# Two buffers for the high and low parts of q and k, two for the turned x, and another order of projections in an attention kernel

## The chip, the cores and the metric

The kernel runs on one core of a Trainium2 chip. The metric is the device time of one execution in microseconds (us). The engines are TensorE (PE for its matmuls, PEld for its weight loads), VectorE (DVE), ScalarE (ACT), GpSimd (POOL) and SyncE (SP), which issues the transfers.

## The reference

A layer of a transformer in float32, for 8 sequences of 512 tokens with 128 features: attention with rotary embedding and a causal mask on the normalised input, then a mixture of a shared and 8 routed experts. The change touches the attention alone.

```
x = x + attn(layernorm(x), Wq, bq, Wkv, bkv, Wo, bo)
x = x + ffn(layernorm(x), ...)          # shared expert + one of 8 by argmax

# attn: 16 heads of 64
q = x @ Wq + bq
kv = x @ Wkv + bkv
k, v = split(kv)
q, k = rope(q), rope(k)                 # per head, halves of 32
scores = einsum('bhqd,bhkd->bhqk', q, k) / sqrt(64)
scores = where(causal, scores, -inf)
out = einsum('bhqk,bhkd->bhqd', softmax(scores), v)
return out @ Wo + bo
```

## The kernel before

The five engines run programs of their own, written out by hand, which meet at semaphores; each engine does its instructions in the order written. Attention goes over 8 batches (one sequence each). A batch has 4 groups (`hg` 0 to 3; the text calls them first, second, third and fourth group) of 4 heads, and a group has 12 steps `t`: 4 heads by 3 units of query blocks. Unit 0 holds query tiles 0 and 1, unit 1 tile 2, unit 2 tile 3, with the keys that the causal mask leaves.

The steps are a pipeline. In step `n` TensorE turns the probabilities of unit `n+1` (`turn_p`, L918), makes the scores of unit `n+3` (`scores`, L906, and the mask, L909), does a piece of the next group's preparation (a chunk), and multiplies unit `n` with V (`values`, L932). VectorE takes the row maxima of unit `n+3` (L653) and the low part of the turned probabilities of `n+1` (`pt_low`, L659). ScalarE makes the exponentials of unit `n+2` (`exp`, L484) and the high part of the turned probabilities of `n+1` (`pt_high`, L492). The scores run three steps ahead, so those of the next group's head 0 are due in step 9, of heads 1 to 3 in steps 0, 3 and 6 of that group.

`SLOT_OF` (L49) says in which step each chunk stands; all engines that serve it use the same step. QB and QA are the two halves of q, KA and KB of k, V01 and V23 of V, all projected for a later group: QB, V01 and V23 for the next one (`g+1`), KA, KB and QA for the one after (`g+2`). OT0 and OT1 turn the normalised output, WO projects it (half of it a step earlier), BACK turns the sum back for the residual, LN2 turns the second norm's rows, LNT turns the next batch's normalised x, and LG is the router. A chunk goes into one of two PSUM banks, and waits until the chunk two before it was read (`bank_read`).

q and k take a long way to the scores. For group G = g+1, during group g:

- ScalarE adds the bias to k's halves (L463) and to q's first half (L469). GpSimd multiplies them with the rotary tables (`k_products` L370, `q_first` L377), VectorE does it for q's second half (L612, step 0). GpSimd adds the products (`rotate`, L385): `rot`.
- ScalarE copies the rounded high part of k and of q into `halves` (`high`, L456), in step 2 for k and step 4 for q. GpSimd writes the low part (`k_low` L390, `q_low` L395).
- When both low parts are written SyncE moves them head by head into `stack` (`stack_head`, L281 and L285): 4 transfers of 192 KB for each head, 16 for a group. The scores read the stack; it has one buffer for each head, so a transfer also waits for the previous group's scores of that head.
- `halves` has one buffer. `high` waits until all four heads of the group before were stacked (`stacked[h] >= 64 * G`, L455).

GpSimd's list for a group (`group_work`, L398) is: rotate q, low part of k, in second groups the norm of the next batch's rows (`norm_rows`), low part of q, in second groups the second norm (`norm2_rows`), first products of q, products of k, rotate k. The norm of x is applied to the next batch in a second group, turned in the third (LNT, step 6), and the result `xt_hi`, `xt_lo` has one buffer, which is overwritten after the last projection from the old one.

The raw weights lie in a tile of their own, `w_raw`, and are split into high and low parts at the start.

## Time and profile before

| | |
|---|---|
| time, median of 3 runs | 1139.05 us (1132.92 to 1139.93) |
| the profiled execution, its time | 1135.83 us |
| its span, first to last instruction | 1134.0 us |
| mean granted TensorE clock | 0.94 |
| TensorE matmuls busy | 949.8 us, 84% |
| VectorE, ScalarE, GpSimd busy | 826.1, 762.5, 722.9 us |
| DMA, mean | 120 GB/s |

Busy time is the time that an engine has an instruction running; the ends of matmuls are modelled, so a busy TensorE is not one at its peak. A wait is named by what ended it. PEclk is the clock granted to TensorE as a share of 2.4 GHz; it is either 0.5 (1.2 GHz) or 1, and a row gives the mean of its stretch.

### The profile page before, as it was taken

The page shows a single profiled execution, that of the slowest core. Times are in us where ns is not written, and L with a number is a line of the kernel's source. Part 1 is how long each engine was busy: PE and PEld are TensorE (multiplying, and loading weights), DVE is VectorE, ACT ScalarE, POOL GpSimd, SP SyncE. Part 2 cuts the span into 40 slices and gives each one's busy share as a digit, 9 for nine tenths or more (in the row PEclk, how much of TensorE's full clock was granted, in tenths as well). Part 3 has the DMA queues.
Part 4 walks back from the last instruction along what each step waited for, and adds up shares of the span by engine and source line. Part 5 has one row for each costly group of instructions (what it writes and reads, how often), then busy time and mean ns, then how long its engine had stood idle before and what let it go on. Part 6 is the DMA issues. An engine that isn't in the chain of part 4 may idle for free. (4 is left out here: it accounts for less than half of the span.)

```text
span 1134.0 us, 25932 instructions
## 1 busy us (share of the span) xinstructions
PE 949.8 (84%) x9149; PEld 734.8 (65%) x9149; DVE 826.1 (73%) x1735; ACT 762.5 (67%) x1932; POOL 722.9 (64%) x451
## 2 busy tenths in 40 slices
PE   3578998888898989889898989898986588879995
PEld 1456766666676766667666767666664466558884
DVE  5767888778787867776786878787876677636663
ACT  4467887778688868777786888787874356524442
POOL 3458667667776676585677767756740286746664
PEclk9689999999899989998998999999998599879998
DMA  6785555666565555556665655566660344212220
GB/s 231 154 161 131 114 112 121 149 140 142 126 142 118 113 131 116 126 125 139 130 145 116 149 115 114 131 129 139 142 152 19 139 148 123 79 44 61 70 62 13
DMA packets 71694, 136.38 MB, mean 120 GB/s; under 512 B 13168, under 2 KB 32502, under 8 KB 71312
## 3 DMA queue, kind: packets, MB, share of 16 engines
q1 hardware_dynamic: 68048, 128.39, 50.3%
q0 software_dynamic: 3520, 6.32, 1.9%
q8 instruction: 77, 1.26, 0.5%
q14 instruction: 49, 0.40, 0.1%
HBM read 20.85 MB, written 11.70 MB: 29 GB/s over the span
## 5 line engine op out<-in xcount | busy, mean ns | idle before, releaser
L653 DVE TENSOR_REDUCE negmax<-ps_s 128x1 f32<-128x128 f32 (+3 forms) x512 | 236.9, 483 | 146.6 <-PE ps_s L909 144.8
L906 PE MATMUL ps_s<-stack 128*128 128x128 f32 (+3 forms) x1024 | 265.8, 362 | 67.8 <-DMA stack<-halves 56.8
L484 ACT ACTIVATE probs<-ps_s,negmax 128x128 f32<-128x128 f32 (+3 forms) x512 | 270.0, 533 | 63.8 <-DVE negmax L653 62.5
L659 DVE TENSOR_TENSOR pt_lo<-ps_pt,pt_hi 128x384 f16<-128x384 f32 (+1 forms) x384 | 228.6, 595 | 42.0 <-ACT pt_hi L492 42.0
L918 PE MATMUL ps_pt<-ident,probs 128*128 128x128 f32 x1280 | 222.5, 289 | 25.2 <-ACT probs L484 24.0
L492 ACT CAST pt_hi<-ps_pt 128x384 f16<-128x384 f32 (+1 forms) x384 | 198.9, 518 | 2.3 <-PE ps_pt L918 1.9
L906 PEld LDWEIGHTS ps_s<-stack 128*128 128x128 f32 x1024 | 149.9, 198 | 76.7 <-DMA stack<-halves 65.5
L370 POOL TENSOR_TENSOR prod<-k_half,rope 128x1024 f32<-128x1024 f32 x64 | 151.6, 2387 | 70.7 <-ACT k_half L463 70.6
L932 PEld LDWEIGHTS ps_o<-v_parts,pt_hi 128*128 128x128 f16 x2560 | 147.8, 99 | 75.0 <-DVE pt_lo L659 26.4
L932 PE MATMUL ps_o<-v_parts,pt_hi 128*128 128x64 f16 x2560 | 166.5, 194 | 13.4 <-DVE pt_lo L659 13.1
L385 POOL TENSOR_TENSOR rot<-prod 128x1024 f32<-128x1024 f32 x62 | 147.0, 2387 | 20.9 <-DVE prod L612 16.1
L918 PEld LDWEIGHTS ps_pt<-ident,probs 128*128 128x128 f32 x1280 | 137.4, 144 | 33.1 <-ACT probs L484 30.6
L932 PE MATMUL ps_o<-v_parts,pt_lo 128*128 128x64 f16 x1280 | 154.5, 194 | 0.0
L377 POOL TENSOR_TENSOR prod<-qa_half,rope 128x1024 f32<-128x1024 f32 x30 | 70.6, 2352 | 102.1 <-ACT qa_half L469 102.1
L932 PEld LDWEIGHTS ps_o<-v_parts,pt_lo 128*128 128x128 f16 x1280 | 117.3, 99 | 0.0
L484 ACT ACTIVATION_READ_ACCUMULATOR probs<-ps_s,negmax 128x1 f32 x512 | 105.6, 206 | 0.0
L463 ACT ACTIVATE k_half<-ps_m,bqk_s 128x512 f32<-128x512 f32 x64 | 44.6, 697 | 87.2 <-PE ps_m L816 87.2
L395 POOL TENSOR_TENSOR halves<-rot,halves 128x1024 fp32r<-128x1024 f32 x31 | 73.3, 2365 | 40.9 <-ACT halves L456 40.9
L909 PE MATMUL ps_s<-causal,ident_b 128*128 128x128 bf16 x512 | 97.7, 232 | 0.0
L390 POOL TENSOR_TENSOR halves<-rot,halves 128x1024 fp32r<-128x1024 f32 x31 | 73.3, 2364 | 23.7 <-ACT halves L456 23.7
L909 PEld LDWEIGHTS ps_s<-causal,ident_b 128*128 128x128 bf16 x512 | 40.4, 100 | 62.6 <-issue 56.6
L456 ACT CAST halves<-rot 128x1024 fp32r<-128x1024 f32 x64 | 66.9, 1045 | 12.3 <-DMA stack<-halves 11.1
(185 smaller groups left out, 1992.6 us busy)
## 6 DMA issues: line engine op xcount, KB each, us to landing
stack<-halves SPq DMA_DIRECT2D x512, 192.0 KB, 3.9
w_raw<-w_experts_dram SPq DMA_DIRECT2D x8, 768.0 KB, 4.9
routed<-zero_row SPq DMA_DIRECT2D x1, 2515.5 KB, 20.0
rows<-routed SPq DMA_DIRECT2D x39, 64.5 KB
xn<-xn_t SPq DMA_DIRECT2D x9, 256.0 KB, 4.3
xt_all<-xt SPq DMA_DIRECT2D x9, 256.0 KB, 4.0
rope<-rope_dram SPq DMA_DIRECT2D x1, 2048.0 KB, 9.6
xt_raw<-xt_all SPq DMA_DIRECT2D x8, 256.0 KB, 4.5
```

The costliest lines, as they stand in the source:

```text
L370: nc.gpsimd.tensor_tensor(prod[:, 0, ab, :, :], k_half[:, ab:ab + 1, :].broadcast_to([P, 2, SEQ]), rope[:, 0, ab, :, :], ALU.mult).then_in ...
L385: nc.gpsimd.tensor_tensor(rot[:, kq, :, :], prod[:, kq, 0, :, :], prod[:, kq, 1, :, :], ALU.add).then_inc(radd, 1)
L390: nc.gpsimd.tensor_tensor(halves[:, :, 3, :], rot[:, 0, :, :], halves[:, :, 0, :].bitcast(F32), ALU.subtract).then_inc(rlo, 1)
L395: nc.gpsimd.tensor_tensor(halves[:, :, 2, :], rot[:, 1, :, :], halves[:, :, 1, :].bitcast(F32), ALU.subtract).then_inc(rlo, 1)
L484: last = nc.scalar.activation(probs[u][:, cols], ps_s[:, j % 2, cols], ACT.Exp, bias=negmax[:, par, i, h:h + 1], accum_out=rowsum[:, par, ...
L492: nc.scalar.copy(pt_hi[u][:, :, :].rearrange("p k q -> p (k q)"), ps_pt[:, j % 2, 0:len(UNITS[u]) * P]).then_inc(pthi, 1)
L653: last = nc.vector.tensor_reduce(negmax[:, par, i, h:h + 1], ps_s[:, j % 2, cols], AX_X, ALU.max, negate=True)
L659: nc.vector.tensor_tensor(pt_lo[u][:, :, :].rearrange("p k q -> p (k q)"), ps_pt[:, j % 2, 0:len(UNITS[u]) * P], pt_hi[u][:, :, :].rearran ...
L906: nc.tensor.matmul(ps_s[:, j % 2, cols], st[:, part, q0:q0 + P], st[:, 0, 0:w], start=(cols.start == 0 and part == 1), stop=False, skip_gr ...
L909: last = nc.tensor.matmul(ps_s[:, j % 2, cols][:, i * P:(i + 1) * P], ident_b[:, :], causal[:, :], start=False, stop=True, skip_group_chec ...
L918: last = nc.tensor.transpose(ps_pt[:, j % 2, k * P:(k + 1) * P], probs[u][:, k * P:(k + 1) * P], ident[:, :])
L932: last = nc.tensor.matmul(out, pt[:, blk, :], v_parts[:, par, v, k, h * DHEAD:(h + 1) * DHEAD], start=(k == 0 and pt is pt_hi[u] and v == ...
```

## The change

`halves` becomes two tiles, used by turns of the group's number, and `high` waits for the stack of the group two before. The second tile holds the raw weights at the start (`w_raw` is now a view of it), so the first use by group 1 waits for the split weights. `xt_hi` and `xt_lo` get two buffers by the batch's number, and the projections take the one of their group's batch.

The steps of the chunks change: QA, KA and KB from 8, 9, 10 to 4, 5, 6; V01 and V23 from 4 and 5 to 9 and 10; WO from 7 to 8; LNT from step 6 of the third group to step 7 of the second; LG from 3 to 11. ScalarE's high parts move from steps 2 and 4 to 0 and 3. GpSimd does the low part of q right behind that of k, the norm of x in first groups and behind the low part, and the first products of q ahead of the second norm.

```
-SLOT_OF = {QB: 0, OT0: 1, OT1: 2, LG: 3, BACK: 3, V01: 4, V23: 5, LNT: 6, WO: 7, QA: 8, KA: 9, KB: 10, LN2: 11}
+SLOT_OF = {QB: 0, OT0: 1, OT1: 2, BACK: 3, LNT: 7, QA: 4, KA: 5, KB: 6, WO: 8, V01: 9, V23: 10, LN2: 11, LG: 11}
...
-    kinds += {1: [BACK, LN2], 2: [LG] if last else [LG, LNT]}.get(hg, [])
+    kinds += {1: [BACK, LN2] if last else [BACK, LN2, LNT], 2: [LG]}.get(hg, [])
...
-    w_raw = sb("aw_raw", [P, NG * (4 * P + GW)], F32)
...
-    xt_hi = sb("xt_hi", [P, SEQ], F16)
-    xt_lo = sb("xt_lo", [P, SEQ], F16)
+    xt_hi = sb("xt_hi", [P, 2, SEQ], F16)
+    xt_lo = sb("xt_lo", [P, 2, SEQ], F16)
...
-    halves = sb("halves", [P, 2, 4, SEQ], F32R)
+    halves = [sb(f"halves{i}", [P, 2, 4, SEQ], F32R) for i in range(2)]
...
+    w_raw = halves[1][:, :, :, :].rearrange("p a k s -> p (a k s)").bitcast(F32)[:, 0:NG * (4 * P + GW)]
...
-                    src = halves[HALF * h:HALF * (h + 1), ab, :, :].bitcast(F32)
+                    src = halves[G % 2][HALF * h:HALF * (h + 1), ab, :, :].bitcast(F32)
...
             def group_work(G, norm=None, norm2=None, next_k=True):
 
                 rotate(G, 1)
                 k_low(G)
+                q_low(G)
                 if norm is not None:
                     norm_rows(norm)
-                q_low(G)
+                if next_k:
+                    q_first(G + 1)
                 if norm2 is not None:
                     norm2_rows(norm2)
                 if next_k:
-                    q_first(G + 1)
                     k_products(G + 1)
                     rotate(G + 1, 0)
...
-                        group_work(NG * b + hg + 1, b + 1 if hg == 1 and not last else None,
+                        group_work(NG * b + hg + 1, b + 1 if hg == 0 and not last else None,
...
-            def high(G, kq, first):
+            def high(G, kq):
 
                 act.wait_ge(radd, 2 * G + kq + 1)
-                if not first:
+                if G == 1:
+                    act.wait_ge(wsplit, len(w_pieces))
+                if G > 1:
                     for h in range(GROUP):
-                        act.wait_ge(stacked[h], 64 * G)
-                nc.scalar.copy(halves[:, :, kq, :], rot[:, kq, :, :]).then_inc(rhi, 1)
+                        act.wait_ge(stacked[h], 64 * (G - 1))
+                nc.scalar.copy(halves[G % 2][:, :, kq, :], rot[:, kq, :, :]).then_inc(rhi, 1)
...
-                            if t == 2:
-                                high(G, 0, False)
-                            if t == 4:
-                                high(G, 1, False)
+                            if t == 0:
+                                high(G, 0)
+                            if t == 3:
+                                high(G, 1)
...
-                        if hg == 2 and not last and t == SLOT_OF[LNT]:
-                            xt_high(b + 1, chunk_at(b, hg, LNT))
+                        if hg == 1 and not last and t == SLOT_OF[LNT]:
+                            xt_high(b + 1, chunk_at(b, hg, LNT, last))
...
-                    project(kind, (hg + 2) % NG, bank)
+                    project(kind, g + 2, bank)
                 elif kind in (QB, V01, V23):
-                    project(kind, (hg + 1) % NG, bank)
+                    project(kind, g + 1, bank)
```

The instructions stand so on three engines. First ScalarE, from the exponential of step 0 of a second group on; `halves<-rot` is a high part, `ot_hi` the copy for OT0 and OT1. Before:

```order
L484 ACTIVATE probs,rowsum<-ps_s,negmax 128x512
L492 CAST pt_hi<-ps_pt 128x384
L484 ACTIVATE probs,rowsum<-ps_s,negmax 128x128
L484 ACTIVATE probs,rowsum<-ps_s,negmax 128x256
L492 CAST pt_hi<-ps_pt 128x512
L498 CAST ot_hi<-ps_m 128x2x256
L484 ACTIVATE probs,rowsum<-ps_s,negmax 128x384
L492 CAST pt_hi<-ps_pt 128x384
L498 CAST ot_hi<-ps_m 128x2x256
L456 CAST halves<-rot 128x2x512
L484 ACTIVATE probs,rowsum<-ps_s,negmax 128x512
L492 CAST pt_hi<-ps_pt 128x384
```

After the change, from the same exponential:

```order
L487 ACTIVATE probs,rowsum<-ps_s,negmax 128x512
L495 CAST pt_hi<-ps_pt 128x384
L459 CAST halves<-rot 128x2x512
L487 ACTIVATE probs,rowsum<-ps_s,negmax 128x128
L487 ACTIVATE probs,rowsum<-ps_s,negmax 128x256
L495 CAST pt_hi<-ps_pt 128x512
L501 CAST ot_hi<-ps_m 128x2x256
L487 ACTIVATE probs,rowsum<-ps_s,negmax 128x384
L495 CAST pt_hi<-ps_pt 128x384
L501 CAST ot_hi<-ps_m 128x2x256
L487 ACTIVATE probs,rowsum<-ps_s,negmax 128x512
L495 CAST pt_hi<-ps_pt 128x384
```

The high part of k stood behind the second `ot_hi`, ahead of the exponential of step 3; it now stands ahead of the exponentials of step 1.

Second, GpSimd in a second group of a batch, from the low part of k (L390) to the rotation of the next group's k and the q rotation behind it (L385 x2). `xn` is the norm of the next batch's x, `xn_t` the second norm. Before:

```order
L390 TENSOR_TENSOR halves<-rot,halves 128x2x512
L335 TENSOR_SCALAR veps<-mv 128x4
L337 TENSOR_TENSOR rstd<-veps,mhalf 128x4
L351 TENSOR_TENSOR xn<-x_res,mv 128x512
L353 TENSOR_TENSOR xn<-xn,rstd 128x512
L395 TENSOR_TENSOR halves<-rot,halves 128x2x512
L342 TENSOR_SCALAR veps<-mv 128x4
L344 TENSOR_TENSOR rstd<-veps,mhalf 128x4
L351 TENSOR_TENSOR xn_t<-x_res,mv 128x512
L353 TENSOR_TENSOR xn_t<-xn_t,rstd 128x512
L377 TENSOR_TENSOR prod<-qa_half,rope 128x1024
L370 TENSOR_TENSOR prod<-k_half,rope 128x1024 x2
```

After the change, the same stretch:

```order
L390 TENSOR_TENSOR halves<-rot,halves 128x2x512
L395 TENSOR_TENSOR halves<-rot,halves 128x2x512
L377 TENSOR_TENSOR prod<-qa_half,rope 128x1024
L342 TENSOR_SCALAR veps<-mv 128x4
L344 TENSOR_TENSOR rstd<-veps,mhalf 128x4
L351 TENSOR_TENSOR xn_t<-x_res,mv 128x512
L353 TENSOR_TENSOR xn_t<-xn_t,rstd 128x512
L370 TENSOR_TENSOR prod<-k_half,rope 128x1024 x2
L385 TENSOR_TENSOR rot<-prod 128x1024 x2
```

The low part of q (L395) now follows that of k at once; the norm of x has gone to the group before.

Third, VectorE in steps 9 to 11 of a first group; `v_parts` is the low part of V, `o_sb` the normalised output. Before:

```order
L653 TENSOR_REDUCE negmax<-ps_s 128x1 x2
L659 TENSOR_TENSOR pt_lo<-ps_pt,pt_hi 128x384
L653 TENSOR_REDUCE negmax<-ps_s 128x1
L659 TENSOR_TENSOR pt_lo<-ps_pt,pt_hi 128x512
L664 RECIPROCAL recip<-rowsum 128x16
L670 TENSOR_TENSOR o_sb<-ps_o,recip 128x512
```

After the change:

```order
L656 TENSOR_REDUCE negmax<-ps_s 128x1 x2
L662 TENSOR_TENSOR pt_lo<-ps_pt,pt_hi 128x384
L649 SCALAR_TENSOR_TENSOR v_parts<-ps_m,v_parts 128x512
L656 TENSOR_REDUCE negmax<-ps_s 128x1
L662 TENSOR_TENSOR pt_lo<-ps_pt,pt_hi 128x512
L649 SCALAR_TENSOR_TENSOR v_parts<-ps_m,v_parts 128x512
L667 RECIPROCAL recip<-rowsum 128x16
L673 TENSOR_TENSOR o_sb<-ps_o,recip 128x512
```

The two low parts of V, which stood in steps 4 and 5, now stand in steps 9 and 10.

## Rows read from the trace of the kernel before

**Rows 1.** The page, part 1: busy time, share, instructions of an engine.

```profile
PE 949.8 (84%) x9149; PEld 734.8 (65%) x9149; DVE 826.1 (73%) x1735; ACT 762.5 (67%) x1932; POOL 722.9 (64%) x451
```

**Rows 2.** Busy time by stretch: the attention loop.

```profile
core 0: us, PE busy (x) PEld busy (x) DVE busy (x) ACT busy (x) POOL busy (x), PEclk, DMA share, GB/s
47.10:862.80 815.70, 720.96 (x7957) 552.76 (x7955) 627.73 (x1340) 629.63 (x1694) 551.18 (x273) 0.97 0.61 130
```

**Rows 3.** The same view: first groups of batches 1 to 6, one and the sum.

```profile
462.30:489.40 27.10, 23.10 (x252) 17.50 (x247) 20.20 (x47) 19.82 (x54) 16.56 (x8) 0.94 0.57 123
...
sum 149.50, PE 131.35 PEld 99.95 DVE 119.75 ACT 118.19 POOL 98.87; mean PE 21.89 PEld 16.66 DVE 19.96 ACT 19.70 POOL 16.48
```

**Rows 4.** The same view: second groups of batches 1 to 6.

```profile
384.00:413.80 29.80, 24.74 (x258) 18.86 (x255) 21.25 (x50) 20.12 (x55) 23.88 (x16) 0.89 0.60 129
...
sum 175.80, PE 148.62 PEld 113.26 DVE 128.05 ACT 120.94 POOL 143.67; mean PE 24.77 PEld 18.88 DVE 21.34 ACT 20.16 POOL 23.94
```

**Rows 5.** The same view: third groups of batches 1 to 6, their sum.

```profile
sum 143.70, PE 137.44 PEld 106.78 DVE 113.84 ACT 121.59 POOL 93.79; mean PE 22.91 PEld 17.80 DVE 18.97 ACT 20.27 POOL 15.63
```

**Rows 6.** The same view: fourth groups of batches 1 to 6, their sum.

```profile
sum 148.20, PE 129.90 PEld 98.99 DVE 114.53 ACT 118.03 POOL 98.86; mean PE 21.65 PEld 16.50 DVE 19.09 ACT 19.67 POOL 16.48
```

**Rows 7.** The same view: batch 0's first two groups, batch 7's second.

```profile
47.10:78.70 31.60, 25.13 (x248) 18.96 (x246) 19.85 (x47) 19.97 (x54) 12.33 (x6) 0.85 1.10 201
78.70:106.80 28.10, 24.00 (x262) 18.39 (x258) 20.81 (x49) 20.23 (x55) 23.51 (x16) 0.94 0.41 88
...
797.10:822.20 25.10, 22.59 (x258) 17.36 (x255) 20.90 (x50) 20.07 (x55) 20.15 (x12) 1.00 0.61 132
```

**Rows 8.** Waits in 155.4 to 772.6: who for whom, us, times, longest.

```profile
PEld ps_s L906 <- DMA stack<-halves: 46.7, 27, 4.1
...
PEld ps_pt L918 <- ACT probs L484: 23.6, 32, 2.4
...
PEld ps_o L932 <- DVE pt_lo L659: 18.8, 42, 0.6
...
ACT halves L456 <- DMA stack<-halves: 9.0, 15, 1.7
```

**Rows 9.** Waits in the whole span.

```profile
PEld ps_s L906 <- DMA stack<-halves: 65.5, 36, 6.0
...
ACT halves L456 <- DMA stack<-halves: 11.1, 19, 1.7
```

**Rows 10.** Timeline of TensorE, a fourth group: start, us, instruction, idle before.

```profile
343.38 0.66 PE L918 MATMUL ps_pt<-ident,probs 128*128 128x128 f32 x4 [0.90 <-ACT probs L484]
...
352.88 0.53 PE L918 MATMUL ps_pt<-ident,probs 128*128 128x128 f32 x3
354.85 0.72 PE L906 MATMUL ps_s<-stack 128*128 128x128 f32 x4 [1.45 <-DMA stack<-halves]
```

**Rows 11.** Timeline of ScalarE, the same group.

```profile
336.67 0.47 ACT L492 CAST pt_hi<-ps_pt 128x384 f16<-128x384 f32 x1
...
341.60 1.05 ACT L456 CAST halves<-rot 128x1024 fp32r<-128x1024 f32 x1 [0.31 <-DMA stack<-halves]
342.55 0.68 ACT L484 ACTIVATE probs<-ps_s,negmax 128x512 f32<-128x512 f32 x1
```

**Rows 12.** Timelines of VectorE, GpSimd and SyncE, the same group.

```profile
337.99 1.28 DVE L612 SCALAR_TENSOR_TENSOR prod<-ps_m,bqk_s,rope 128x1024 f32<-128x1024 f32 x1
...
346.76 2.36 POOL L395 TENSOR_TENSOR halves<-rot,halves 128x1024 fp32r<-128x1024 f32 x1 [1.68 <-ACT halves L456]
...
349.14 0.55 SPq L281 DMA_DIRECT2D stack<-halves  x1
```

**Rows 13.** Timelines of GpSimd and TensorE, a second group.

```profile
391.70 2.36 POOL L390 TENSOR_TENSOR halves<-rot,halves 128x1024 fp32r<-128x1024 f32 x1 [0.61 <-ACT halves L456]
...
397.80 2.37 POOL L395 TENSOR_TENSOR halves<-rot,halves 128x1024 fp32r<-128x1024 f32 x1
...
406.36 1.22 PE L906 MATMUL ps_s<-stack 128*128 128x128 f32 x4 [3.88 <-DMA stack<-halves]
```

**Rows 14.** Groups of instructions by line in 155.4 to 772.6: VectorE's V parts.

```profile
L646 DVE SCALAR_TENSOR_TENSOR v_parts<-ps_m,v_parts 128x512 f16<-128x512 f32 x48 | 33.0, 688 | 1.7 <-ACT v_parts L476 0.8
```

49 lines of the change are left out of this document (25 added, 24 removed).

## The prediction

> **What bounds the kernel now.** I read the busy shares first, then the wide stretches, then who waited for whom, then one ordinary group and one second group instruction by instruction. TensorE is the busiest engine, 84% of the span [rows 1], and 815.7 of 1134.0 us are the attention loop with its 32 groups of 12 steps [rows 2]; the change touches nothing else, so the routing and the experts behind it cost what they cost. I take batches 1 to 6 (24 groups, 617.2 us) as the sample: their four kinds of group sum to 149.5, 175.8, 143.7 and 148.2 us, six of each [rows 3 to 6], so 24.9, 29.3, 24.0 and 24.7 us for a first, second, third and fourth group of a batch. In an ordinary group TensorE is busy for 21.65 us [rows 6] and VectorE and ScalarE for 19 to 20: TensorE sets the pace and stops about 3 us.
>
> Where it stops: in those 24 groups the weight loads waited 46.7 us for the transfer of the stack of the next group, 23.6 us for an exponential of ScalarE and 18.8 us for the low part of a probability tile [rows 8]. The first stands in one place, step 9, where the scores of the next group's head 0 are due: its transposes of P begin at 352.88 and the scores at 354.85, after 1.45 us without a matmul [rows 10]. In a second group the same wait is 3.88 us [rows 13]. The chain behind it: ScalarE's copy of q (step 4), GpSimd's low part of q (346.76, 2.36 us), the first of 16 stack transfers at 349.14, and 5.7 us until the scores start [rows 12]. In second groups GpSimd's low part of q has the layer norm of the next batch ahead of it: the k part ends at 394.06 and the q part begins at 397.80, so 3.7 us later [rows 13].
>
> **The change, step by step.** *The stack comes earlier.* Three things now hold the low part of q back: ScalarE's copy in step 4, the norm of x, and the low part of k. Afterwards the copy stands in step 3, the norm behind the low part, and the k rotation is done in the group before. GpSimd can then start the q rotation when VectorE's product is there (337.99 + 1.28 = 339.27 [rows 12]) and needs three operations of 2.37 us with about 0.1 us ahead of each: 346.6 instead of 349.12, 2.5 us earlier. That is more than the 1.45 us lost in step 9, and in second groups it is 2.5 + 3.7 = 6.2 against 3.9. ScalarE's copy in step 3 doesn't delay it: the exponential of step 3 begins at 342.55 [rows 11], and exponential, copy of P and copy of q (0.7 + 0.5 + 1.0) end near 344.8, before GpSimd has the low part of k. I take the whole wait: **-46.7 us**.
>
> *The clock.* In second groups the granted clock falls to 0.88 to 0.94 after the long wait. Six of them hold 148.62 us of TensorE busy time [rows 4]; the last batch's second group, at clock 1.00, holds 22.59 [rows 7], so 6 x 22.59 = 135.5 and 13.1 us are the clock's. One first group, 462.30, adds 23.10 against 21.65 for its five fellows, 1.4 us [rows 3]. Without stops the clock should stay up: **-14.5 us**. The Trainium skill (TensorE: Matmul & The Clock Gate, HAM oscillation) says that a wait for a DMA brings the clock down and that the loss is half of the throttled time; the clocks of the rows agree that it falls behind the wait. By its account the loss would be half of twice (1 - clock) x length, 18.7 us here, and the total some 4 us lower; I keep the busy times of the rows.
>
> *ScalarE no longer waits for the buffer.* The copy of k's high part in step 2 waits until the stack of the group before has left the single buffer: 9.0 us in the sample [rows 8], and the exponential of step 3 stands behind it (341.60, idle 0.31, then 342.55), so that TensorE's transposes of step 4 wait 0.90 us for it [rows 10, 11]. With two buffers that data left a group ago: **-9.0 us**. The copies themselves, two of 1.05 us, only move from steps 2 and 4 to 0 and 3. The exponential wait left over (23.6 - 9.0 = 14.6) moves with them, from step 4 to step 2; I count 0, between -14.6 (it goes) and +25 (24 x 1.04, none of the copy in step 0 hidden).
>
> *The V parts move to steps 9 and 10.* Two of VectorE's operations of 0.688 us [rows 14] leave steps 4 and 5 and come to stand just ahead of its heaviest steps: 11 (normalising), 0 (normalising and the 1.28 us product), 1 and 2. There it already lags, 18.8 / 24 = 0.78 us per group for low parts. The addition of the output projection (0.68 us) goes from step 7 to 8 and stays ahead of the stretch. The idle time that VectorE had in step 9 was TensorE's wait, and that goes. Hidden wholly they cost 0, not at all 1.38 us a group. In the current order the same two operations stand behind the heavy steps with at most 0.78 us showing, so I take a quarter of 1.38: 24 x 0.35 = **+8.4 us**.
>
> *The projections move within steps that TensorE fills either way*: q's first half and k go to steps 4 to 6, each three matmuls of 512 columns, V to 9 and 10; the sum is the same, and I count 0. ScalarE's 0.7 us copies in 4 to 6 fall where VectorE is now relieved.
>
> *GpSimd.* Its group now runs from the q rotation to the next group's k rotation, 7 x 2.37 = 16.6 us, and 3.7 us more for a norm in first and in second groups. From 339.27 that ends, with gaps, near 360.2. The next group's first copy of ScalarE stands after its copy of P (ends 337.14 [rows 11]), which comes 22.6 us later if the group shrinks by 2, at 359.7. So in first groups it is half a us late, and whatever stands behind it on ScalarE, the exponential first, waits as long; second groups are longer by their three extra chunks and hide it. Seven groups: **+3.5 us**. The norm of x that precedes it needs statistics that VectorE makes in step 3 of the same group, some 1.8 us of small operations that end about when the low part of q does.
>
> *Two buffers for x* cost nothing: turning x in group 1 is the same four transposes and two copies. The raw weights in the second buffer are read long before group 1's copy.
>
> *The other eight groups.* The whole program has 65.5 us of stack wait and 11.1 of ScalarE's [rows 9], so 18.8 and 2.1 outside the sample. The first group's 6.0 I leave: its transfers share the DMA engines with the zero fill (share 1.10 [rows 7]). So -12.8, -2.1, -1.4 for the clock of the group at 78.70 (24.00 - 22.59), and 7 x 0.35 = +2.5: **-13.8 us**.
>
> Sum: -46.7 - 14.5 - 9.0 + 8.4 + 3.5 - 13.8 = -72.1. The profiled execution took 1135.83 us, which gives 1063.7; the median of the three runs is 3.2 us above it, which gives 1067. I say **1066 us**. One per cent, 11 us, is about what a measurement can tell from no change.
>
> **The rivals.** *Stack still late.* The 2.5 us rest on GpSimd's three operations in a row, and TensorE itself comes to step 9 a little sooner (0.4 us from ScalarE's wait, up to 0.9 if the whole wait of step 4 goes): the margin is 0.2 to 0.7 us (2.5 - 1.45 less 0.4 to 0.9). If it isn't there, the ordinary waits stay: 46.7 less six of 4 us is 23 in 18 groups, some 6 more outside, together 29 of which most would stay: 1066 + 25 = 1091. For it: the thin margin. Against it: transfers that start earlier find the DMA engines emptier.
>
> *VectorE or ScalarE becomes the bound.* Both have 19 to 20 busy us of a group that shrinks to 22 or 23. If the V operations show in full (1.03 us more in 31 groups), 1066 + 32 = 1098.
>
> *All waits shrink.* If the leftover exponential wait goes as well (14.6 x 31 / 24 = 19) and neither V nor GpSimd shows (11 + 3.5), 1033.
>
> *Slower.* One mechanism could do it: ScalarE takes its work in order, and the copy of k's high part now stands in step 0, ahead of the exponentials that every later step needs. If GpSimd's k rotation ends late, everything waits. With x us more for each of GpSimd's seven operations, 16 groups with a norm lose 7x and the 15 others 7x less the 3.2 us that they have in hand (359.7 against 339.27 + 17.2). To get from 1066 above 1150 takes 217x - 48 = 84, so x = 0.6 us: the point from which this decides is an operation of 3.0 us where the rows have 2.37. GpSimd's rows show 2.36 and 2.37 us beside any work of the others, which speaks against it. At 0.7 us more: 1066 + 104 = 1170.
>
> **How the numbers follow.** Forecast 0.67; stack still late 0.12; VectorE or ScalarE the bound 0.11; all waits shrink 0.05; slower 0.05. The forecast's own range is 1050 to 1082 (the unknown terms at half their bounds). The range 1045 to 1102 takes in the second and third cases. Leaving out the fourth, the fifth and the far ends, it holds a little over 8 in 10. Faster by over 1% (below 1128): the first four cases less a remainder for a mixture of the second and third, 0.92; within 1%, that remainder, 0.03; slower, 0.05.
>
> **What would show it.** Right: no stack wait in step 9 of ordinary groups; second groups near 23.5 us at clock 1.00, ordinary ones at 22 to 23; GpSimd's low part of q ending some 11.5 us after a group's start; no wait of ScalarE's high copies for a transfer. Wrong: stack waits of 1 us and more that remain in step 9, weight loads waiting for low parts well over 0.8 us a group, or ScalarE idle ahead of its step 0 copy for GpSimd.

## The result and the profile after

The changed kernel takes **1044.6 us** (median of 4 runs, 1043.1 to 1046.2) where the kernel before took 1136.0 beside it: a ratio of 0.920, with a 95% interval of 0.915 to 0.924. The profiled execution took 1046.20 us, span 1044.4. The forecast was 1066 us with a range of 1045 to 1102: the direction was right, and the gain is 91 us instead of 70, so that the time lies 0.4 us below the range.

The page's first part [rows 1 was before] and the attention loop as a stretch, with the part behind it [rows 2]; columns are us, then busy us and instructions of each engine, granted clock, DMA share, GB/s:

```profile
PE 925.2 (89%) x9149; PEld 723.1 (69%) x9149; DVE 825.0 (79%) x1735; ACT 748.9 (72%) x1932; POOL 718.9 (69%) x451
```

```profile
47.40:774.00 726.60, 695.29 (x7956) 541.15 (x7954) 627.31 (x1340) 616.15 (x1694) 547.82 (x273) 0.99 0.68 146
...
774.00:1044.40 270.40, 210.61 (x1126) 170.28 (x1122) 168.04 (x339) 113.14 (x212) 154.80 (x161) 0.88 0.26 78
```

The loop is 89.1 us shorter (815.7 before); what lies ahead of it and behind it moved by half a us together. So the whole gain stands in the loop, as assumed. Its 24 groups of batches 1 to 6, 617.2 us before, now take 545.3, which is 71.9 less where the steps of the forecast add up to 58.3 less. The sums of the four kinds of group, against 149.5, 175.8, 143.7 and 148.2 [rows 3 to 6]:

```profile
sum 135.60, PE 128.67 PEld 98.88 DVE 119.94 ACT 115.39 POOL 102.95; mean PE 21.44 PEld 16.48 DVE 19.99 ACT 19.23 POOL 17.16
...
sum 140.70, PE 135.28 PEld 106.58 DVE 129.70 ACT 121.05 POOL 122.86; mean PE 22.55 PEld 17.76 DVE 21.62 ACT 20.17 POOL 20.48
...
sum 137.50, PE 133.45 PEld 103.95 DVE 116.67 ACT 117.90 POOL 108.58; mean PE 22.24 PEld 17.32 DVE 19.45 ACT 19.65 POOL 18.10
...
sum 131.50, PE 128.10 PEld 99.03 DVE 109.67 ACT 114.10 POOL 98.24; mean PE 21.35 PEld 16.50 DVE 18.28 ACT 19.02 POOL 16.37
```

A fourth group is now 21.9 us long with 21.35 us of TensorE busy: almost nothing is left there. The waits in the same 24 groups answer to [rows 8]:

```profile
PEld ps_pt L923 <- ACT probs L487: 15.9, 48, 0.6
PEld ps_o L937 <- issue: 12.6, 18, 0.9
PEld ps_o L937 <- DVE pt_lo L662: 9.1, 30, 0.4
PEld ps_s L911 <- DMA stack<-halves: 3.5, 7, 1.2
```

The wait for the stack fell from 46.7 to 3.5, and ScalarE's wait for the buffer (9.0) has no row any more. Two things are not as forecast: the wait for the low parts of P fell too (18.8 to 9.1), where the forecast added 8.4, and GpSimd has time in hand:

```profile
POOL rot L385 <- issue: 105.1, 24, 7.2
```

That is 4.4 us a group in which GpSimd stands ahead of its q rotation. The row names no engine; in the group below the rotation begins at 308.92 and VectorE's product for it, which the rotation reads, ends at 308.78.

One fourth group in detail answers to [rows 10 to 12]. TensorE at the start of step 4 and in step 9, GpSimd and SyncE (start, us, instruction, idle before in brackets):

```profile
311.91 0.66 PE L923 MATMUL ps_pt<-ident,probs 128*128 128x128 f32 x4
...
321.50 0.53 PE L923 MATMUL ps_pt<-ident,probs 128*128 128x128 f32 x3
321.78 0.70 PE L911 MATMUL ps_s<-stack 128*128 128x128 f32 x4
```

```profile
308.92 2.37 POOL L385 TENSOR_TENSOR rot<-prod 128x1024 f32<-128x1024 f32 x1 [6.08 <-issue]
311.24 2.36 POOL L390 TENSOR_TENSOR halves<-rot,halves 128x1024 fp32r<-128x1024 f32 x1
313.56 2.36 POOL L395 TENSOR_TENSOR halves<-rot,halves 128x1024 fp32r<-128x1024 f32 x1
...
315.95 0.55 SPq L281 DMA_DIRECT2D stack<-halves  x1
```

GpSimd does the rotation and both low parts without a gap and ends at 315.92, 11.2 us after the group's start at 304.73 (the forecast said 11.5; in first and second groups it is 12.0). The first transfer goes at 315.95. In step 9 the scores follow the transposes after 0.28 us; before they came 1.97 us behind them, with 1.45 us idle. And the transposes of step 4 (311.91), which waited 0.90 us for the exponential, wait for nothing.

The starts of TensorE's transposes give the length of each step. Medians over the batches, in us, and their sum; each row of the table is worked out from the start times of one step and the next:

| step | 0 | 1 | 2 | 3 | 4 | 5 | 6 | 7 | 8 | 9 | 10 | 11 | sum |
|---|---|---|---|---|---|---|---|---|---|---|---|---|---|
| before, first group | 1.88 | 1.60 | 2.24 | 2.67 | 1.83 | 2.10 | 1.88 | 1.80 | 1.89 | 3.46 | 1.80 | 1.31 | 24.47 |
| after, first group | 2.44 | 2.12 | 1.73 | 1.64 | 2.13 | 1.91 | 1.86 | 1.80 | 1.89 | 1.87 | 1.81 | 1.24 | 22.44 |
| before, fourth group | 1.88 | 1.61 | 2.23 | 2.72 | 1.83 | 2.10 | 1.88 | 1.80 | 1.90 | 3.57 | 1.80 | 1.31 | 24.65 |
| after, fourth group | 1.86 | 1.84 | 1.83 | 1.64 | 2.13 | 1.92 | 1.86 | 1.80 | 1.89 | 1.87 | 1.81 | 1.24 | 21.68 |

Step 9 lost 1.6 to 1.7 us, as forecast. Step 3 lost 1.0 to 1.1 us, of which the buffer's wait explains 0.44 (below). Step 2 lost 0.4 to 0.5 us, steps 0 and 1 of the first groups became 1.1 us longer, and step 4 became 0.3 us longer. These are the places to explain.

### The profile page after: what moved, and what is told of

Read it like the earlier page. It is cut to its first block and busy times, and to the rows that moved or that the text cites. A ratio compares the mean times of both kernels' runs of the same rounds, so it can differ in the third digit from the quotient of the medians.

```text
span 1044.4 us, 25930 instructions
## 1 busy us (share of the span) xinstructions
PE 925.2 (89%) x9149; PEld 723.1 (69%) x9149; DVE 825.0 (79%) x1735; ACT 748.9 (72%) x1932; POOL 718.9 (69%) x451
## 5 line engine op out<-in xcount | busy, mean ns | idle before, releaser
L911 PE MATMUL ps_s<-stack 128*128 128x128 f32 (+3 forms) x1024 | 259.6, 355 | 17.0 <-DVE wo_lo L790 9.1
L385 POOL TENSOR_TENSOR rot<-prod 128x1024 f32<-128x1024 f32 x62 | 147.7, 2382 | 156.6 <-issue 138.3
L923 PE MATMUL ps_pt<-ident,probs 128*128 128x128 f32 x1280 | 219.0, 286 | 13.4 <-ACT probs L487 9.1
L495 ACT CAST pt_hi<-ps_pt 128x384 f16<-128x384 f32 (+1 forms) x384 | 201.0, 523 | 1.9 <-PE ps_pt L923 1.9
L937 PEld LDWEIGHTS ps_o<-v_parts,pt_hi 128*128 128x128 f16 x2560 | 145.6, 98 | 71.0 <-issue 16.4
L937 PE MATMUL ps_o<-v_parts,pt_hi 128*128 128x64 f16 x2560 | 164.1, 193 | 11.7 <-DVE pt_lo L662 11.3
L911 PEld LDWEIGHTS ps_s<-stack 128*128 128x128 f32 x1024 | 146.5, 194 | 19.6 <-DMA stack<-halves 9.5
L923 PEld LDWEIGHTS ps_pt<-ident,probs 128*128 128x128 f32 x1280 | 134.6, 142 | 21.5 <-ACT probs L487 20.8
L487 ACT ACTIVATION_READ_ACCUMULATOR probs<-ps_s,negmax 128x1 f32 x512 | 108.0, 211 | 0.0
L390 POOL TENSOR_TENSOR halves<-rot,halves 128x1024 fp32r<-128x1024 f32 x31 | 73.5, 2370 | 0.0
L395 POOL TENSOR_TENSOR halves<-rot,halves 128x1024 fp32r<-128x1024 f32 x31 | 73.4, 2366 | 0.0
L479 ACT ACTIVATE v_parts<-ps_m 128x512 f16<-128x512 f32 x64 | 38.2, 597 | 37.1 <-PE ps_m L819 37.1
## 6 DMA issues: line engine op xcount, KB each, us to landing
routed<-zero_row SPq DMA_DIRECT2D x1, 2515.5 KB, 18.7
```

The costliest lines, as they stand in the source:

```text
L385: nc.gpsimd.tensor_tensor(rot[:, kq, :, :], prod[:, kq, 0, :, :], prod[:, kq, 1, :, :], ALU.add).then_inc(radd, 1)
L390: nc.gpsimd.tensor_tensor(halves[G % 2][:, :, 3, :], rot[:, 0, :, :], halves[G % 2][:, :, 0, :].bitcast(F32), ALU.subtract).then_inc(rlo, 1)
L395: nc.gpsimd.tensor_tensor(halves[G % 2][:, :, 2, :], rot[:, 1, :, :], halves[G % 2][:, :, 1, :].bitcast(F32), ALU.subtract).then_inc(rlo, 1)
L487: last = nc.scalar.activation(probs[u][:, cols], ps_s[:, j % 2, cols], ACT.Exp, bias=negmax[:, par, i, h:h + 1], accum_out=rowsum[:, par, ...
L495: nc.scalar.copy(pt_hi[u][:, :, :].rearrange("p k q -> p (k q)"), ps_pt[:, j % 2, 0:len(UNITS[u]) * P]).then_inc(pthi, 1)
L911: nc.tensor.matmul(ps_s[:, j % 2, cols], st[:, part, q0:q0 + P], st[:, 0, 0:w], start=(cols.start == 0 and part == 1), stop=False, skip_gr ...
```

## The experiments

All times are medians. "Loop" is the time from the turn of P in step 0 of the first group to the last turn of P, in the profiled execution. It is the better measure for small differences: the part behind it, which the change does not touch, varied from 270 to 278 us (the last section shows two cases). But it is one execution of each kernel, and the first group of the first batch scatters in it: it took 31.6 us before, 25.6 to 31.1 us in the other runs, and 28.9 to 30.2 us in three runs whose first groups are the same code. So a loop difference of one or two us is not read, and larger ones are given without that group where it matters.

### Which half brings the early stack

**Two buffers alone.** The kernel before, with the two tiles of `halves` and the wait for the group two before:

```
-    halves = sb("halves", [P, 2, 4, SEQ], F32R)
+    halves = [sb(f"halves{i}", [P, 2, 4, SEQ], F32R) for i in range(2)]
...
-                        act.wait_ge(stacked[h], 64 * G)
+                        act.wait_ge(stacked[h], 64 * (G - 1))
```

> The kernel before with two buffers for the high and low parts and nothing else. Theory A (the gain is the stack wait of step 9, the clock behind it, and ScalarE's wait for the buffer): ScalarE's 11.1 us of waits for a transfer go and with them as much of TensorE's wait for the exponential; step 9 keeps its waits. About 11 us faster than before (1136), 1125. Rival B (the exponential waits because of where the copy stands, not because it waits itself): under 4 us faster, 1132 or more.

Measured: 1121.5 us, ratio 0.988 (0.986 to 0.990), loop 794.7. ScalarE's wait is gone, step 3 went from 2.67 to 2.23 us, and step 9 stayed at 3.5. By the medians of the time this is 14.5 us, a little more than the 11.1 us of wait that the buffer removes. Of the loop's 21.0 us 6.0 lie in the first group of the first batch, 15.0 in all others.

**GpSimd's order alone.** The kernel before, with the low part of q ahead of the norm:

```
                 k_low(G)
+                q_low(G)
                 if norm is not None:
                     norm_rows(norm)
-                q_low(G)
```

> The kernel before with GpSimd's low part of q ahead of the norm of x, still in second groups. Theory A: in seven second groups the stack comes 3.7 us earlier, the wait of 3.9 us falls to well under 1, and the clock stays at 1.00: 7 x 3.7 + 14 = 40 us faster, 1096; other groups as before. Rival B (something else holds second groups, such as the second norm or VectorE's statistics): less than 15 us faster.

Measured: 1114.6 us, ratio 0.978 (0.974 to 0.982), loop 790.7: 21 us, between the two. Second groups fell from 28.6 to 24.9 us (sums of the medians by step) as the first theory said, but part came back:

```profile
PEld ps_s L906 <- DMA stack<-halves: 48.1, 35, 2.4
PEld ps_pt L918 <- ACT probs L484: 37.7, 51, 2.3
...
ACT halves L456 <- DMA stack<-halves: 15.8, 25, 1.6
```

With one buffer ScalarE now waits 15.8 us for the transfers (11.1 before [rows 9]). Most of the rise is in third groups (0.8 to 4.7 us), which became 0.8 us longer. I take it that the long stop of a second group had also been the time in which the transfers caught up, and that without it the copies of the next group meet them.

**Both, and the copy of q in step 3**, with V, q and k still projected where they were:

```
-                            if t == 4:
-                                high(G, 1, False)
+                            if t == 3:
+                                high(G, 1, False)
```

> The kernel before with two buffers, the low part of q ahead of the norm, and ScalarE's copy of q in step 3 instead of 4; no projection and no norm moves to another step or group. Theory A: the low part of q ends some 1.3 us earlier in ordinary groups, about their whole wait: stack wait from 65 to under 15 us, clock 1.00, ScalarE's wait gone: 75 us faster, 1060. Rival B (the earlier k projection and rotation is what makes the stack early): the ordinary waits of 1.5 us stay in 24 groups, 1085 to 1095.

Measured: 1058.6 us, ratio 0.931 (0.927 to 0.934), loop 733.7, 82.0 less than before. The forecast's terms for the stack, the clock and the buffer, the other eight groups included, are 46.7 + 14.5 + 9.0 + 12.8 + 2.1 + 1.4 = 86.5. So this part of the sum is right to 4.5 us. Step 9 is 1.86 us in first and fourth groups, and the low part of q ends 12.1 us after their start (14.2 before), so rival B fell: the stack is early without the earlier projection of k. Steps 4 and 5 became 0.30 us longer and 0.18 us shorter in first groups, so the copy of q in step 3 costs about 0.1 us a group, which is in the 82.0. The gain is more than the two alone add up to (21.0 and 25.0 us of the loop); the copy in step 3 was not run alone.

**The change with one buffer.** The changed kernel, `halves` one tile, and the wait for the group before:

```
-    halves = [sb(f"halves{i}", [P, 2, 4, SEQ], F32R) for i in range(2)]
+    halves = [sb("halves0", [P, 2, 4, SEQ], F32R)] * 2
...
-                if G > 1:
+                if G > 0:
                     for h in range(GROUP):
-                        act.wait_ge(stacked[h], 64 * (G - 1))
+                        act.wait_ge(stacked[h], 64 * G)
```

> The changed kernel with one buffer for the high and low parts again; ScalarE's copy of k in step 0 then waits until the stack of the group before has been transferred. Theory A: in the changed kernel the last of these transfers lands 7.0 us after a group's start and the copy begins 2.9 us after it, so ScalarE is held about 4 us in each of 31 groups, of which TensorE sees 3 or more: 1045 + 95 or more, 1140 to 1175, and slow clock on top. Rival B (the second buffer is not needed once the order is changed): 1045 to 1060.

Measured: 1168.7 us, slower than before (ratio 1.028, 1.026 to 1.030).

```profile
ACT halves L459 <- DMA stack<-halves: 100.8, 31, 4.3
...
PEld ps_pt L923 <- ACT probs L487: 116.5, 40, 4.9
```

The copy in step 0 waits 3.3 us a group for the buffer, and TensorE gets that wait back as one for exponentials: the exponential stands behind the copy in ScalarE's order. This is the slower rival's mechanism, by the buffer instead of GpSimd. Of the loop the second buffer gives 21.0 us alone, and 116.9 (843.5 to 726.6) beside the early copies.

### What the V parts cost

Here I first thought that the forecast's +8.4 us was the step that failed: that VectorE's operations already cost as much in steps 4 and 5.

**Twice in steps 9 and 10.** VectorE makes each low part of V once more into a spare tile:

```
+                    nc.vector.scalar_tensor_tensor(out=v_scratch[:, :], in0=ps_m[:, bank, :], scalar=V_DOWN, in1=vp[:, 0, :],
+                                                   op0=ALU.mult, op1=ALU.subtract).then_inc(vdup, 1)
```

> The changed kernel with VectorE's low part of V made twice in each of steps 9 and 10, once into a spare tile: 2 x 0.69 us more for VectorE in 31 groups (43 us), at the very place to which the change moved these operations. Theory P (the prediction's: a quarter of such an operation shows, 0.35 us per 1.38): 11 us slower than the changed kernel, 1056; if nothing of it is hidden, 1088. Theory Q (VectorE has room there): within 4 us of 1045.

Measured: 1083.1 us, ratio 0.950 (0.944 to 0.956), loop 758.6: 32.0 us more than after, 1.03 a group of the 1.38 added. VectorE has no room there for more.

**Twice in steps 4 and 5**, the same edit in the kernel with the early stack:

> Two buffers, the order of GpSimd and the copy of q in step 3, but V still projected in steps 4 and 5; VectorE makes each low part of V twice, once into a spare tile. Theory C (VectorE carries its lag from its heavy steps 11, 0, 1 and 2 on into steps 4 and 5, so an operation there costs nearly what it costs in steps 9 and 10, and the forecast charged for the move what was already paid): 0.7 to 1.2 us more for a group than with V made once there, attention 757 to 772 us instead of 734.9, 1080 to 1096 us in all. Rival H (what stands in steps 4 and 5 is hidden, and the move to 9 and 10 has a price of its own that something else paid back): under 0.3 us more for a group, attention under 745 us, 1056 to 1068 us.

Measured: 1079.5 us, ratio 0.951 (0.946 to 0.957), loop 754.6: 20.9 us more than with V made once, 0.67 a group. Just under what theory C expected, and far from H.

**Left out**, in both kernels (the operation is replaced by the semaphore's count, from the third group on):

```
+                if G > 1:
+                    dve.sem_inc(v2, 1)
+                else:
```

> The changed kernel, with VectorE's low part of V left out from the third group on (the old values stay). It prices the two operations of 0.69 us in steps 9 and 10 by leaving them out. Theory C: they show with 0.3 to 1.0 us a group, so the attention is 9 to 30 us shorter, and the waits for the low parts of P fall most: 1015 to 1040 us. Rival H (TensorE itself sets the pace there and only a longer queue shows, as with the operation made twice): less than 0.15 us a group, 1041 to 1050 us.

> Two buffers, the order of GpSimd and the copy of q in step 3, V projected in steps 4 and 5, and VectorE's low part of V left out from the third group on. Theory C: the operations cost there, behind the heavy steps, about what they cost in steps 9 and 10 or more, 0.3 to 1.0 us a group, so 1028 to 1050 us where the kernel with them took 1058.6. Rival H: hidden there, under 0.15 us a group, 1054 to 1060 us.

The two loops, first of the changed kernel, then of the one with V in steps 4 and 5:

```profile
47.00:764.80 717.80, 692.37 (x7957) 541.58 (x7955) 595.37 (x1280) 617.52 (x1694) 547.97 (x273) 0.99 0.68 148
```

```profile
47.20:782.00 734.80, 696.06 (x7957) 540.81 (x7956) 596.11 (x1280) 626.66 (x1694) 549.08 (x273) 1.00 0.67 145
```

VectorE is busy for 32 and 29 us less (60 operations fewer). In steps 9 and 10 this gives 8.9 us (726.6 to 717.8, just under what theory C expected; 0.55, 0.19, 0.36 and 0.02 us in the four kinds of group, 0.28 on average). In steps 4 and 5 it gives nothing on balance (733.7 to 734.8): second groups become 0.55 us shorter, where step 6 falls from 2.47 to 1.90, and third groups 0.5 us longer; what holds those stays open. In time: 1041.3 us (ratio 0.918, 0.913 to 0.923) and 1054.2 (0.929, 0.924 to 0.934). So theory C falls for steps 4 and 5: there the operations cost nothing on balance, ahead of the heavy steps 0.28 us a group, and the forecast's term (0.35) was about right. The kernels with the operation made twice had misled me: they give the price of a second operation, not that of the one that is there.

### What had been left out of the sum

Without V's low parts the changed kernel's loop is still 17.0 us shorter than that of the kernel with only the early stack (717.8 and 734.8). Between these two lie the moved projections, the norm of x and the x buffers, and ScalarE's copy of k in step 0 instead of 2. The changed kernel with that one copy put back:

```
-                            if t == 0:
+                            if t == 2:
                                 high(G, 0)
```

> The changed kernel with ScalarE's copy of k's high part back in step 2; all else as changed. Theory K (steps 2 and 3 were set by ScalarE: two exponentials, two copies of P, the copy for OT1 and both high parts of 1.05 us; the gain that the forecast did not count is that the copy of k left them, which the earlier projection of k makes possible): steps 2 and 3 go back to 2.05 to 2.24 and 2.23 us, steps 0 and 1 to 1.88 and 1.6 to 1.9, fourth groups take 22.4 to 22.6 instead of 21.69, the attention 738 to 748 us instead of 727, 1057 to 1068 us in all. Rival L (the gain lies in the projections themselves, three matmuls of 512 columns in steps 4 to 6 where V's twelve stood, or in the order of the chunks): under 0.15 us more for a group, attention under 732 us, 1043 to 1053 us.

Measured: 1069.3 us, ratio 0.942 (0.936 to 0.948), loop 746.1: **19.4 us more** than after, 0.60, 0.60, 0.56 and 0.59 us in the four kinds of group. In the first groups steps 2 and 3 are 2.24 and 2.23 us again instead of 1.73 and 1.64, and step 1 is 1.62 instead of 2.12. Fourth groups take 22.27 us, a little under what was expected, and the time lies 1 us above the expected range, the loop within it. ScalarE in a fourth group of that kernel, the exponential of step 0 and the stretch from that of step 2 on, and TensorE's turn of P behind it:

```profile
311.85 0.69 ACT L487 ACTIVATE probs<-ps_s,negmax 128x512 f32<-128x512 f32 x1 [1.38 <-DVE negmax L656]
...
315.65 0.58 ACT L487 ACTIVATE probs<-ps_s,negmax 128x384 f32<-128x384 f32 x1 [0.56 <-DVE negmax L656]
...
316.23 0.47 ACT L495 CAST pt_hi<-ps_pt 128x384 f16<-128x384 f32 x1
316.59 0.60 ACT L501 CAST ot_hi<-ps_m 128x512 f16<-128x512 f32 x1
317.06 1.07 ACT L459 CAST halves<-rot 128x1024 fp32r<-128x1024 f32 x1
318.01 0.71 ACT L487 ACTIVATE probs<-ps_s,negmax 128x512 f32<-128x512 f32 x1
...
319.04 1.08 ACT L459 CAST halves<-rot 128x1024 fp32r<-128x1024 f32 x1
...
318.86 0.66 PE L923 MATMUL ps_pt<-ident,probs 128*128 128x128 f32 x4 [0.49 <-ACT probs L487]
```

From 315.65 to 320.1 ScalarE has no idle time: the copy of k stands between the copy for OT1 and the exponential of step 3, and TensorE waits 0.49 us for that exponential. The same stretch of the changed kernel, with the copy of k ahead of the exponentials of step 1:

```profile
305.47 0.69 ACT L487 ACTIVATE probs<-ps_s,negmax 128x512 f32<-128x512 f32 x1 [1.37 <-DVE negmax L656]
...
306.51 1.05 ACT L459 CAST halves<-rot 128x1024 fp32r<-128x1024 f32 x1
...
309.28 0.58 ACT L487 ACTIVATE probs<-ps_s,negmax 128x384 f32<-128x384 f32 x1
...
311.07 0.69 ACT L487 ACTIVATE probs<-ps_s,negmax 128x512 f32<-128x512 f32 x1 [0.27 <-DVE negmax L656]
```

ScalarE waits 1.4 us ahead of the exponential of step 0 in both groups, and the copy stands behind that wait. What the copy fills is the idle time ahead of the exponential of step 2: ScalarE waits 0.56 us there for VectorE's row maximum with the copy in step 2 (at 315.65), and not at all after (309.28). Over all groups the medians of this wait are 0.73 us in first, second and third groups and 0.56 in fourth ones, and 0 after. Ahead of the exponential of step 3 ScalarE is now the one that waits, for VectorE's row maximum.

By steps the copy in step 0 delays the exponentials of step 1, and step 1 of first groups is 2.12 us instead of 1.62. But step 2 is 1.73 instead of 2.24, so the two together take the same (3.85 and 3.86), and the gain is step 3, 1.64 instead of 2.23. In the fourth group above VectorE works from 302.67 to 313.6 without a gap, so I read steps 1 and 2 as set by VectorE.

TensorE's waits over the loop (47 to 800 us) have to be read by steps too. First the kernel with the copy in step 2, then after:

```profile
PEld ps_o L937 <- DVE pt_lo L662: 29.6, 67, 0.8
PEld ps_pt L923 <- ACT probs L487: 27.3, 63, 0.9
```

```profile
PEld ps_pt L923 <- ACT probs L487: 20.8, 62, 0.6
...
PEld ps_o L937 <- DVE pt_lo L662: 14.3, 45, 0.8
```

Of the 27.3 us for exponentials 18.3 stand ahead of the turn of step 4, which needs the exponential of step 3. After, none do: that is the gain. The copy in step 0 brings 12.3 us of wait ahead of the turn of step 2, and takes the wait for low parts in step 2 from 17.2 to 1.7: there TensorE stops a step earlier, for about as long. So the row that names VectorE fell by 15.3 us though VectorE does the same 1340 operations in both loops, and the one that names ScalarE by 6.5 only, though what was moved was ScalarE's.

The moved projections make this possible rather than paying by themselves: with them and the copy in step 2 the loop is 12.4 us longer than that of the kernel with the early stack (746.1 and 733.7), of which 8.9 are V's. In the kernel with the early stack GpSimd rotates k and then q from 308.43 on, so the rotation of k ends some 5 us into its group (start 305.7), too late for a copy in step 0:

```profile
308.43 4.70 POOL L385 TENSOR_TENSOR rot<-prod 128x1024 f32<-128x1024 f32 x2
```

### Does ScalarE's copy in step 0 still cost something, and can V go elsewhere?

**The norm of x behind the k rotation**, so that GpSimd's k rotation ends earlier, and, with it, **the copy of k in step 11 of the group before** (except ahead of third groups):

```
-                if norm is not None:
-                    norm_rows(norm)
                 if next_k:
                     q_first(G + 1)
...
                     rotate(G + 1, 0)
+                if norm is not None:
+                    norm_rows(norm)
```

```
-                            if t == 0:
+                            if t == 0 and (G == 1 or hg == 2):
                                 high(G, 0)
...
+                            if t == STEPS - 1 and hg != 1 and G + 1 < NG * BATCH:
+                                high(G + 1, 0)
```

> The changed kernel with GpSimd's norm of x behind the rotation of the next group's k instead of ahead of its products. Theory P (the norm makes ScalarE's copy of k half a us late in the group after each first group): 3.5 us faster, 1041. Theory Q (GpSimd's chain has room, as ScalarE shows no wait ahead of that copy): no difference, 1043 to 1046.

> As the kernel with the late norm, and ScalarE's copy of k's high part stands in step 11 of the group before instead of step 0, except ahead of third groups. Theory P (the copy of 1.05 us ahead of the exponentials is what makes steps 0 and 1 last 4.56 us in first and second groups, against 3.48 in the kernel before): those steps lose 0.5 to 1 us in three of four groups, 1020 to 1033. Theory Q (VectorE, with its two normalisations and the product, sets steps 0 to 3): within 5 us of 1044.

Measured: 1051.3 us (ratio 0.924, 0.919 to 0.929), loop 728.2, and 1053.3 us (0.925, 0.921 to 0.930), loop 728.3, against 726.6 after (727.4 in a repetition, below). So neither gives anything, as theory Q said of both. With the copy in step 11 the wait for exponentials falls from 20.8 to 12.4 us and that for low parts rises from 14.3 to 25.3: step 1 is 1.62 instead of 2.12 us, step 2 is 2.23 instead of 1.73. Steps 1 to 3 of first groups together take 5.50 us, 5.49 after, and 6.09 with the copy in step 2. So the copy costs nothing in step 0 that another place would give back: taken out of it, TensorE stops in step 2 instead of step 1, for as long.

**V at other steps.** Four tries, each with another table of steps, V in 7 and 9, in 3 and 7, in 4 and 5, and in 4 and 9:

```
-SLOT_OF = {QB: 0, OT0: 1, OT1: 2, BACK: 3, LNT: 7, QA: 4, KA: 5, KB: 6, WO: 8, V01: 9, V23: 10, LN2: 11, LG: 11}
+SLOT_OF = {QB: 0, OT0: 1, OT1: 2, BACK: 3, LNT: 10, QA: 4, KA: 5, KB: 6, WO: 8, V01: 7, V23: 9, LN2: 11, LG: 11}
...
+SLOT_OF = {QB: 0, OT0: 1, OT1: 2, BACK: 3, LNT: 9, QA: 4, KA: 5, KB: 6, WO: 8, V01: 3, V23: 7, LN2: 11, LG: 11}
...
+SLOT_OF = {QB: 0, OT0: 1, OT1: 2, BACK: 3, V01: 4, V23: 5, QA: 6, KA: 7, KB: 8, WO: 9, LNT: 10, LN2: 11, LG: 11}
...
+SLOT_OF = {QB: 0, OT0: 1, OT1: 2, BACK: 3, V01: 4, QA: 5, KA: 6, KB: 7, WO: 8, V23: 9, LNT: 10, LN2: 11, LG: 11}
```

The last two also have GpSimd's second norm ahead of the first products of q:

```
+                if norm2 is not None:
+                    norm2_rows(norm2)
                 if next_k:
                     q_first(G + 1)
-                if norm2 is not None:
-                    norm2_rows(norm2)
```

> The changed kernel with V projected in steps 7 and 9 instead of 9 and 10, and x turned in step 10 instead of 7: VectorE's second low part of V no longer stands next to its heavy steps 11 to 2. Theory P: the V operations cost 0.35 us a group where they are, so up to 11 us faster, 1034 to 1040. Theory Q: no difference, 1041 to 1048.

> The changed kernel with V projected in steps 3 and 7 and x turned in step 9 of the second group: a try for a faster version. Left out, VectorE's low parts of V gave 8.9 us of the attention in steps 9 and 10 and nothing in steps 4 and 5. Theory C2 (they cost only where VectorE still works off steps 11, 0, 1 and 2): the attention 718 to 722 us, 1036 to 1045 us. Rival M (in step 3 they stand behind ScalarE's copy of q and hold its exponentials, so the loss only changes its place): attention 726 us or more, 1046 to 1058 us.

> A try for a faster version. The changed kernel with V projected in steps 4 and 5, where its low parts cost nothing in the kernel with only the earlier stack; q's first half and k in 6 to 8, the output projection in 9, x turned in step 10 of the second group, and GpSimd's second norm ahead of the first products of q. ScalarE's copies of the high parts stay in steps 0 and 3. Theory C3 (the price of V goes, and GpSimd, which waits 4 us a group ahead of its q rotation, still ends k's rotation before step 0): groups of 21.7 to 23.2 us, the attention 716 to 721 us instead of 727, 1034 to 1043 us. Rival M3 (ScalarE then has V's high parts where step 3's copy of q is still being worked off, or GpSimd ends k's rotation too late, and the exponentials behind the copy in step 0 wait): attention 728 us or more, 1046 to 1065 us.

> The same with V in steps 4 and 9, q's first half and k in 5 to 7, the output projection in 8 and x turned in step 10: only one of VectorE's two operations leaves the stretch that costs, and GpSimd gets q and k one step later instead of two. Theory C3: half of the gain, the attention 721 to 725 us, 1038 to 1045 us; if GpSimd is what spoils the version with steps 4 and 5, this one is the better. Rival M3: attention 727 us or more, 1045 to 1058 us.

Measured, with the loop behind each: 7 and 9, 1052.9 us, 728.6; 3 and 7, 1055.1 us, 734.5; 4 and 5, 1046.5 us (ratio 0.922, 0.919 to 0.926), 723.4; 4 and 9, 1053.8 us, 731.9. The changed kernel once more, beside the kernels with the operation left out:

> The changed kernel itself, beside the three kernels of this call. Both theories: 1044 to 1051 us; the attention from its first turn of P to its last near 728 us, the rest of the span 270 to 276 us. It gives the spread that lies between calls.

Measured: 1049.7 us (1043.8 to 1054.8), ratio 0.924 (0.917 to 0.930), loop 727.4. None of the four is faster than it by more than the scatter, and none reaches the loop that its theory of a gain named. With 4 and 5 the loop is 3 to 4 us shorter (1.5 to 2.5 without the first group of the first batch), of the 8.9 that leaving V out gave. Step 0 of its first groups falls from 2.44 to 1.94 us as the theory says, but step 8 is 2.54 instead of 1.89 in all groups, and step 10, 1.15 instead of 1.81, gives that back in three of the four kinds only; step 11 is 1.51 instead of 1.24 in first and fourth groups. So part of the price comes back where the chunks now stand; what sets step 8 there stays open.

## Why the prediction was off

The profiled execution went from 1135.83 to 1046.20 us, by 89.6, where the forecast's sum was 72.1. Loop lengths of the runs give each part its size:

| part | forecast | measured | from |
|---|---|---|---|
| stack, clock, buffer, with the other eight groups | -86.5 | -82.0 | before to the kernel with the early stack (-78.4 without the first group of the first batch) |
| ScalarE's copy of k out of step 2 | 0 | -19.4 | the copy put back (-18.5 without it) |
| V parts in steps 9 and 10, 31 groups | +10.9 | +8.9 | left out |
| GpSimd late for the copy in step 0 | +3.5 | 0 | no wait of ScalarE for it; the norm moved behind changed nothing |
| rest of the loop, and outside it | 0 | +2.9 | what is left |
| sum | -72.1 | -89.6 | |

The parts are not quite additive (a copy put back with V in steps 9 and 10 need not cost what it costs without), and the rest of the loop, 3.4 us, holds that as well. Outside the loop it is -0.5.

- **The step that failed** is the sentence "The copies themselves, two of 1.05 us, only move from steps 2 and 4 to 0 and 3 ... I count 0, between -14.6 (it goes) and +25". The low end was the answer: 24 groups of 0.59 us are 14.1 us in the sample, and the sample missed its forecast by 13.6. The row that I had named it, 14.6 us of wait for exponentials beyond the buffer's. What I didn't read is where ScalarE stood idle in the group of [rows 11]:

```profile
338.63 0.59 ACT L498 CAST ot_hi<-ps_m 128x512 f16<-128x512 f32 x1 [0.20 <-PE ps_m L883]
339.76 0.58 ACT L484 ACTIVATE probs<-ps_s,negmax 128x384 f32<-128x384 f32 x1 [0.54 <-DVE negmax L653]
```

It had 0.74 us of idle time in steps 1 and 2, ahead of the copy of k at 341.60, and none but the buffer's 0.31 from 339.76 to the exponential that TensorE's turn of step 4 waits for. The change moved the copy from behind that idle time to ahead of it, and a group is 0.56 to 0.60 us shorter for it. The leftover wait did move to step 2, as I said (12.3 us in the loop), but TensorE had stopped there anyway, for low parts of P (15.7 us in step 2 of the kernel before). "Busy 19 to 20 of 23 us" hid both.
- **The stack** went as forecast, by the same times: the low part of q ends 11.2 to 12.0 us after the start (11.5 forecast), 1.6 us are gone from step 9, second groups are at 23.4 (23.5) and clock 1.00. The rival "stack still late" did not happen: the margin of 0.2 to 0.7 us was enough in ordinary groups, and 3.5 us of wait remain in the sample. Two of its reasons did not bear: the kernel with the early stack has the gain without the k rotation of the group before, and by the forecast's own sum ScalarE's copy of q (344.8) comes 0.6 us behind the low part of k (339.27 and two operations, 344.2). After the change the copy ends at 313.17 and the low part of k at 313.60, because the exponential of step 3 begins 6.3 us after the group's start instead of 7.6.
- **The clock.** TensorE's busy time in second groups fell from 148.62 to 135.28 us, and 13.1 were forecast; the first group with the low clock fell from 23.10 to 21.62, and 1.4 were forecast. But in the sample it fell by 21.8 us in all (547.31 to 525.50), of which 5.8 in third and fourth groups, whose clock was 1.00 before too; so the fall isn't the clock's alone. The kernel with the early stack, whose groups hold the same chunks as before, has 14.8, 2.8, 1.8 and 1.3 us less in second, first, third and fourth groups. The first two make 17.6, and 14.5 if what the last two lost without any low clock is taken off: the forecast's 14.5 lies at the low end. The Trainium skill (TensorE: Matmul & The Clock Gate, HAM oscillation) gave an estimate of 18.7 by its account of half the throttled time, above both; the runs don't separate the clock's part further.
- **The buffer** gave 14.5 us alone by the medians of the time and 21.0 by the loop, where its wait, 9.0 and 2.1 outside the sample, was 11.1. The median lengths of its groups (0.33, 0.45, 0.01 and 0.62 us shorter) make 11 of the 21, and 6.0 lie in the first group of the first batch, which scatters. The profiled execution was also the fastest of its four (1117.3 us).
- **V** was right in size (0.35 forecast, 0.28 measured) and came out in the opposite sign in the wait rows: TensorE's wait for low parts fell by 9.7 us because a wait for exponentials ahead of step 2 took its place (17.2 to 1.7 in step 2 with the copy alone moved).
- **GpSimd** was half a us late by my sum in first groups, and ScalarE never waited for it in after. Its operations have the forecast's durations (2.36, 2.37 us).
- **All waits shrink**, at 1033 us and a chance of 0.05, was the nearest rival. Its main term, 19 us for the exponential wait over 31 groups, is the 19.4 measured. From 1066: 19.4 less for the copy and 3.5 less for GpSimd, V as forecast, is 1043.1, against 1044.6. That the two 19s agree to half a us is in part luck: the kernel with the early stack has 13.4 us of this wait in the whole loop, none of it in third groups, and the changed kernel with the copy put back 18.3, 4.9 of it in third groups.

The slower rival named GpSimd; the run with one buffer shows that its place was well chosen: whatever makes the copy in step 0 late is paid in full by the exponentials behind it (1168.7 us).

## What to carry to other kernels

Price a moved instruction by the idle time of its own engine between the old place and the new one, in the timeline, not by the group's average busy share: a copy of 1.05 us that went from behind 0.56 to 0.73 us of idle time to ahead of it gave 0.6 us in each of 31 groups. Read waits by step and not by their sum: the wait that the copy brought to step 2 took the place of another and cost nothing, and the row of an engine that did the same work fell by 15 us. To price an operation that is there, leave it out; making it twice gave 1.03 and 0.67 us where leaving it out gave 0.28 and, on balance, nothing.
